# A small ViT block on one core: dense part in two halves of three token groups, memory term added in the attention bank, probabilities normalised by GpSimd

### Which function is being tuned?

```python
def reference(x, cls_tok, ...):
    h = _L0_tok_ref(x, L0_tok_W_proj, L0_tok_b_proj, L0_tok_pos_emb)
    h = jnp.concatenate([jnp.broadcast_to(cls_tok, (h.shape[0], 1, h.shape[2])), h], axis=1)
    h = h + _L0_attn_ref(_layernorm(h, axis=-1), ...)
    h = h + _L0_ffn_ref(_layernorm(h, axis=-1), ...)
    return h
...
            # attention: 4 heads of 64, causal within an image
            p = jax.nn.softmax(aw, axis=-1)
            attn = jnp.einsum('bhqk,bhkd->bhqd', p, v)
            sq = jax.nn.elu(q) + 1.0
            A_mem = jnp.einsum('bhsd,hde->bhse', sq, mem) / (jnp.einsum('bhsd,hdo->bhso', sq, z) + 1e-06)
            g = jax.nn.sigmoid(betas)
            out = g * A_mem + (1.0 - g) * attn
            out = out.transpose(0, 2, 1, 3).reshape(b, s, d)
            out = out @ Wo.T + bo
...
        # mixture of 8 experts, 2 for each token, at most C = 185 tokens each
        logits = jnp.clip(xf @ router_w.T, -CLAMP, CLAMP)
        top_v, top_i = jax.lax.top_k(logits, K)
        oh = (experts[:, None] == jnp.arange(E)[None, :]).astype(jnp.int32)
        pos = jnp.take_along_axis(jnp.cumsum(oh, axis=0) - 1, experts[:, None], axis=1)[:, 0]
        buf = jnp.zeros((E * C + 1, D), x.dtype).at[slot].set(xf[tokens])
        gu = jnp.einsum('ecd,efd->ecf', xb, w12)
        g, u = jnp.split(gu, 2, axis=-1)
        h = jax.nn.silu(g) * u
        yb = jnp.einsum('ecf,edf->ecd', h, w3).reshape(E * C, D)
```

### What was edited?

- Each group gets a 112th, padding column, and Q, K and the memory term's denominators are computed per half of three groups. The order of work on each engine is written out as a list instead of loops with lags; the attention of the first three groups stands between the second half's V, Q and K.
- The memory term: elu(q)+1 is multiplied by the spread inverse denominators on VectorE, and the product with the memory matrix (already multiplied by the gate) is added up in the PSUM bank that attention uses. ScalarE then copies that bank.
- GpSimd multiplies the probabilities by their inverse sums, adds the output bias to h (a one-row matmul did that before), splits the Q, K, V weights' low halves, and scales the V weights by 1 - gate.
- The router's gamma and beta are folded into its weights and a constant row. Exp of q is taken straight from PSUM.
- Scores use two banks instead of four. The loads of patches and weights are issued in another order, the embedding weights in three parts; 12 bf16 matmuls on a constant tile stand ahead of the first embedding in place of two on the loaded weights.

```diff
+TC = (GROUPS - 1) * GP + ROWS[-1] + ROWS[-1] % 2
+TP = GROUPS * GP
+HALVES = (slice(0, HALF_GROUPS * GP), slice(HALF_GROUPS * GP, TC))
+SPAN = [min(GP, TC - g * GP) for g in range(GROUPS)]
+WP_PARTS = 3
...
+        E_BANK, T_BANK, V_BANK, QK_BANK, MEM_BANK = (0, 1), 2, 3, ((4, 5, 6, 7), (6, 7, 6, 7)), 7
+        S_BANK = (4, 5)
+        PT_BANK, PV_BANK, WO_BANK = 0, 1, 6
+        XT_BANK, ROUTER_BANK = 2, 3
...
+            load_x(0)
+            sp.wait_ge(in_wp[0], 16)
+            load_x(1)
+            sp.dma_start(pos[:, :], pos_cls).then_inc(in_pos, 16)
+            sp.dma_start(bias[:, :], bias_rows).then_inc(in_pos, 16)
+            sp.wait_ge(in_wp[WP_PARTS - 1], 16)
+            load_x(2)
+            sp.dma_start(w_sb[:, 2, :, :], wqkvoT[:, 2, :, :]).then_inc(in_wv, 16)
+            sp.wait_ge(in_x[1], 16)
+            load_x(3)
+            sp.wait_ge(in_x[2], 16)
+            load_x(4)
+            sp.dma_start(w_sb[:, 0:2, :, :], wqkvoT[:, 0:2, :, :]).then_inc(in_wqk, 16)
+            load_x(5)
+            sp.wait_ge(in_wqk, 16)
...
+            def keep_warm(passes):
+                pe.wait_ge(warm_set, 1)
+                for n in range(passes):
+                    pe.matmul(bank[MEM_BANK][:, :], warm[:, 0:P], warm[:, :], start=True, stop=True)
...
+            def project_in(which, hf, m):
+                if m == 0 and which == 0:
+                    pe.wait_ge(hnT_lo_done, HALF_GROUPS * (hf + 1))
+                if m == 0 and hf == 0:
+                    pe.wait_ge(w_hi_done, which + 2)
+                    pe.wait_ge(w_lo_done, which + 2)
+                if hf == 1 and which == 0:
+                    pe.wait_ge(k_done, m + 1)
+                    if m == 1:
+                        pe.wait_ge(sqs_done, 2)
+                if hf == 1 and which == 1:
+                    pe.wait_ge(q_done, 2 + m + 1)
+                    pe.wait_ge(qexp_done, 2 + m + 1)
+                o, rows = bank[QK_BANK[hf][2 * which + m]][:, 0:width(hf)], slice(m * P, (m + 1) * P)
...
+            def spread(hf, m):
+                if m == 0:
+                    pe.wait_ge(denT_done, hf + 1)
+                else:
+                    pe.wait_ge(sqs_done, 2 * hf + 1)
+                pe.matmul(bank[MEM_BANK][:, 0:width(hf)], head_rows[:, m, :], denT[:, HALVES[hf]],
+                          start=True, stop=True).then_inc(spread_in_psum, 1)
...
+                if g % HALF_GROUPS == 0:
+                    pe.wait_ge(sqs_done, 2 * (g // HALF_GROUPS) + 2)
                 if g >= 1:
                     pe.wait_ge(ao_done, g)
+                for m in range(2):
+                    pe.matmul(bank[PV_BANK][:, m * R:(m + 1) * R], mem_bd[:, m, :], sqT[:, m, cols(g)],
+                              start=(m == 0), stop=False, skip_group_check=True)
                 for hd in range(HEADS):
                     rows = slice(HD * (hd % 2), HD * (hd % 2) + HD)
                     mm = pe.matmul(bank[PV_BANK][rows, (hd // 2) * R:(hd // 2 + 1) * R],
-                                   v_sb[0:R, g, hd * HD:(hd + 1) * HD], probsT[0:R, g % 2, hd, 0:R], start=True, stop=True)
+                                   v_sb[0:R, g, hd * HD:(hd + 1) * HD], probsT[0:R, g % 2, hd, 0:R], start=False, stop=True,
+                                   skip_group_check=True)
                 mm.then_inc(pv_done, 1)
...
-                pe.matmul(bank[WO_BANK][0:R, 0:D], ones_row[:, 0:R], bo_row[:, :], start=True, stop=False)
                 for k in range(2):
                     mm = pe.matmul(bank[WO_BANK][0:R, 0:D], aoT[:, g % 2, k, 0:R], w_sb[:, 3, k, :],
-                                   start=False, stop=(k == 1))
+                                   start=(k == 0), stop=(k == 1))
                 mm.then_inc(wo_done, 1)
...
+                o = bank[ROUTER_BANK][0:R, 0:EXPERTS]
+                pe.matmul(o, ones_row[:, 0:R], router_c[:, :], start=True, stop=False)
                 pe.wait_ge(xnT_done, g + 1)
                 for k in range(KD):
-                    mm = pe.matmul(bank[ROUTER_BANK][0:R, 2 * P:2 * P + EXPERTS], xnT[:, g % 2, k, 0:R],
-                                   router_sb[:, k, :], start=(k == 0), stop=(k == KD - 1))
+                    mm = pe.matmul(o, xnT[:, g % 2, k, 0:R], router_g[:, k, :], start=False, stop=(k == KD - 1))
                 mm.then_inc(logits_in_psum, 1)
...
-            memory_den()
-            pe.wait_ge(k_done, 4)
-            pe.wait_ge(mask_set, 1)
...
+            keep_warm(12)
+            embed(0)
+            embed(1)
+            embed(2)
+            turn_hn(0)
+            embed(3)
+            turn_hn(1)
+            value(0)
+            embed(4)
+            turn_hn(2)
+            embed(5)
+            project_in(QUERY, 0, 0)
+            project_in(QUERY, 0, 1)
+            project_in(KEY, 0, 0)
+            project_in(KEY, 0, 1)
+            value(1)
+            turn_hn(3)
             score(0)
+            value(2)
+            turn_hn(4)
+            denominators(0)
+            value(3)
+            turn_hn(5)
+            turn_den(0)
             score(1)
-            memory_turn()
-            memory()
-            for t in range(GROUPS + 7):
-                for lag, stage in ((6, route), (3, turn_probs), (4, project), (6, count), (5, turn_xn), (0, score), (3, attend)):
-                    if 0 <= t - lag < GROUPS and not (stage == score and t - lag < 2):
-                        stage(t - lag)
+            spread(0, 0)
+            value(4)
+            turn_probs(0)
+            project_in(QUERY, 1, 0)
+            spread(0, 1)
+            score(2)
+            value(5)
+            project_in(KEY, 1, 0)
+            turn_probs(1)
+            attend(0)
+            project_in(QUERY, 1, 1)
+            project(0)
+            project_in(KEY, 1, 1)
+            attend(1)
+            score(3)
+            denominators(1)
+            turn_probs(2)
+            turn_den(1)
+            project(1)
+            spread(1, 0)
+            attend(2)
...
+            project(5)
+            count(3)
+            turn_xn(4)
+            route(4)
+            count(4)
+            turn_xn(5)
+            route(5)
+            count(5)
...
             def exp_q(n):
-                m, hf = WIDE[n]
-                act.wait_ge(qneg_done, n + 1)
-                act.activation(qneg[:, m, half(hf)], qneg[:, m, half(hf)], ACT.Exp).then_inc(qexp_done, 1)
+                hf, m = n // 2, n % 2
+                act.wait_ge(q_in_psum, n + 1)
+                act.activation(qexp[:, m, HALVES[hf]], bank[QK_BANK[hf][m]][:, 0:width(hf)], ACT.Exp).then_inc(qexp_done, 1)
...
+            def copy_ao(g):
+                R = ROWS[g]
+                act.wait_ge(pv_done, g + 1)
+                if g >= 2:
+                    act.wait_ge(wo_done, g - 1)
+                act.activation(aoT[:, g % 2, :, 0:R], bank[PV_BANK][:, 0:2 * R].rearrange("p (m c) -> p m c", m=2),
+                               ACT.Copy).then_inc(ao_done, 1)
...
+            split_x(0)
+            split_wp(0)
+            split_wp(1)
+            split_wp(2)
+            gates_exp()
+            split_x(1)
+            split_x(2)
+            split_x(3)
+            split_w(2)
+            split_x(4)
+            copy_hnT(0)
+            split_w(0)
+            split_w(1)
+            split_x(5)
+            copy_hnT(1)
+            copy_v(0)
+            copy_hnT(2)
+            copy_q(0)
+            exp_q(0)
+            copy_q(1)
+            exp_q(1)
+            copy_k(0)
+            copy_k(1)
+            copy_hnT(3)
...
+            def elu_q(n):
+                hf, m = n // 2, n % 2
+                dve.wait_ge(qexp_done, n + 1)
+                then(dve.tensor_scalar(qexp[:, m, HALVES[hf]], qexp[:, m, HALVES[hf]], 1.0, None, ALU.min))
                 dve.wait_ge(q_done, n + 1)
-                dve.tensor_scalar(qneg[:, m, half(hf)], qT[:, m, half(hf)], 0.0, None, ALU.min).then_inc(qneg_done, 1)
-            for n, (m, hf) in enumerate(WIDE):
-                dve.wait_ge(qexp_done, n + 1)
-                dve.scalar_tensor_tensor(out=sqT[:, m, half(hf)], in0=qT[:, m, half(hf)], scalar=0.0,
-                                         in1=qneg[:, m, half(hf)], op0=ALU.max, op1=ALU.add).then_inc(sq_done, 1)
+                dve.scalar_tensor_tensor(out=sqT[:, m, HALVES[hf]], in0=qT[:, m, HALVES[hf]], scalar=0.0,
+                                         in1=qexp[:, m, HALVES[hf]], op0=ALU.max, op1=ALU.add).then_inc(sq_done, 1)
...
+            def scale_sq(hf, m):
+                dve.wait_ge(spread_in_psum, 2 * hf + m + 1)
+                dve.tensor_tensor(sqT[:, m, HALVES[hf]], sqT[:, m, HALVES[hf]], bank[MEM_BANK][:, 0:width(hf)], ALU.mult).then_inc(sqs_done, 1)
...
+                    dve.tensor_reduce(negmax[0:R, g, hh::2], bank[S_BANK[hh]][0:R, 0:2 * R].rearrange("p (h c) -> p h c", h=2),
+                                      AX_X, ALU.max, negate=True).then_inc(max_done, 1)
...
```

(215 more changed lines are left out.)

536 lines of the change are left out of this document (248 added, 288 removed).

### What does the profiler show before the change?

The page is one execution under the profiler, slowest core; times in us unless marked ns, Lnnn a source line. Parts: engine busy times, 40 slices in busy tenths (PEclk is TensorE's granted clock), DMA queues, the critical chain, the costliest instruction groups (busy, mean ns, idle before and its releaser), DMA issues.

```text
span 247.1 us, 3587 instructions
## 1 busy us (share of the span) xinstructions
PE 221.4 (90%) x1323; PEld 191.9 (78%) x1323; DVE 83.4 (34%) x283; ACT 76.2 (31%) x224; POOL 47.3 (19%) x46
## 2 busy tenths in 40 slices
PE   1979999899988985969999999999999999999970
PEld 0678899447655544459999999999999999999970
DVE  7478944435586444202211111111111111111120
ACT  3345235345352104023522232322222323222220
POOL 2103400000024336300004004022040040220404
PEclk9979999655796555699999999999999999999996
DMA  7947995410002112167429057095290680410101
GB/s 236 329 141 188 338 328 215 203 53 0 21 18 63 58 60 69 49 174 249 183 64 446 5 218 305 0 369 174 81 428 12 212 316 0 170 12 0 23 9 17
DMA packets 10331, 36.04 MB, mean 146 GB/s; under 512 B 3342, under 2 KB 6642, under 8 KB 8010
## 3 DMA queue, kind: packets, MB, share of 16 engines
q1 hardware_dynamic: 7546, 32.84, 36.5%
q0 software_dynamic: 2336, 2.13, 4.4%
q10 hardware_dynamic: 432, 0.85, 1.0%
HBM read 31.31 MB, written 5.35 MB: 148 GB/s over the span
## 4 chain that ended last, share of the span: by engine, by line
PE 75%; DMA 7%; DVE 6%; ACT 3%; POOL 3%; issue 3%; SPq 1%; POOLq 1%
PE bank L560 33%; PE bank L572 16%; DMA x_flat<-in 5%; PE bank L491 4%; PE bank L544 3%; PE bank L445 2%; PE bank L489 2%; PE bank L458 1%; PE bank L585 1%; PE bank L470 1%; POOL token_rows L1075 1%; PE bank L508 1%; PE bank L480 1%; PE bank L444 1%; POOL rstd L1067 1%
## 5 line engine op out<-in xcount | busy, mean ns | idle before, releaser
L560 PE MATMUL bank<-xb,w 128*128 128x185 f32 x512 | 91.4, 321 | 1.1 <-ACT xb L756 1.1
L560 PEld LDWEIGHTS bank<-xb,w 128*128 128x128 f32 x512 | 81.9, 190 | 1.6 <-issue 1.2
L1038 DVE TENSOR_TENSOR hid<-bank,sg 128x185 f32<-128x185 f32 x64 | 22.5, 351 | 113.5 <-ACT sg L768 113.5
L572 PE MATMUL bank<-hid,w 128*128 128x185 f32 x256 | 50.2, 319 | 0.0
L768 ACT ACTIVATE sg<-bank 128x185 f32<-128x185 f32 x64 | 20.9, 327 | 89.0 <-PE bank L560 89.0
L1092 POOL DMA_INDIRECT out<-yw,slot_token x16 | 23.8, 1490 | 118.4 <-ACT yw L788 109.1
L572 PEld LDWEIGHTS bank<-hid,w 128*128 128x128 f32 x256 | 42.1, 189 | 0.0
L1075 POOL DMA_INDIRECT token_rows<-rowbuf,dest x12 | 11.6, 969 | 18.6 <-DVE dest L997 16.7
L342 PE MATMUL bank<-wp_hi,x_hi 128*111 128x256 f32 x36 | 12.1, 337 | 1.9 <-DVE x_lo L844 1.8
L343 PE MATMUL bank<-wp_lo,x_hi 128*111 128x256 f32 x36 | 11.2, 311 | 0.0
L344 PE MATMUL bank<-wp_hi,x_lo 128*111 128x256 f32 x36 | 11.0, 307 | 0.0
(11 more groups left out here) (148 smaller groups left out, 263.5 us busy)
## 6 DMA issues: line engine op xcount, KB each, us to landing
w<-in SPq DMA_DIRECT2D x8, 2048.0 KB, 10.6
w<-in SPq DMA_DIRECT2D x8, 1024.0 KB, 4.8
x_flat<-in SPq DMA_DIRECT2D x6, 333.0 KB, 12.7
token_rows<-rows_in SPq DMA_DIRECT2D x1, 1728.0 KB
rows_in<-token_rows SPq DMA_DIRECT2D x8, 144.0 KB
w_sb<-in SPq DMA_DIRECT2D x1, 1024.0 KB, 12.2
wp_sb<-in ACTq DMA_DIRECT2D x2, 384.0 KB, 5.7
out<-h SPq DMA_DIRECT2D x5, 111.0 KB
```

Of the source, the lines that this page charges most:

```text
L560: mm = pe.matmul(o, w[:, part, k, :], xb[b][:, k, :], start=(k == 0), stop=(k == KD - 1))
L572: mm = pe.matmul(bank[YT_BANK[k]][:, 0:NS], w3[e % 2][:, fc, k * P:(k + 1) * P], hid[:, step % 4, :], start=(fc == 0), stop=(fc == FC - 1))
L1038: dve.tensor_tensor(hid[:, step % 4, :], bank[GU_BANK[step % len(GU_BANK)]][:, NS:2 * NS], sg[:, step % 2, :], ALU.mult).then_inc(hid_done, 1)
```

### What were the times without the change?

| what | value |
| --- | --- |
| time, median of 3 runs | 250.86 us (248.28 to 251.29) |
| span of the profiled execution | 247.1 us |
| TensorE busy | 221.4 us (90%) |
| VectorE / ScalarE / GpSimd busy | 83.4 / 76.2 / 47.3 us |
| first embedding matmul | 8.18 us |
| first score | 42.64 us |
| first transpose of the experts' part | 106.21 us |

### Did it help?

The kernel now needs 4.5% less time.

The changed kernel takes 238.80 us (median of 4 runs, 238.54 to 240.05) against 251.07 us before (248.28 to 252.51): 12.3 us less. The ratio is 0.955, with a 95% interval of 0.947 to 0.962.

The account below looks back on a forecast made before the run. The prediction took TensorE, at half clock, as the limit almost throughout the dense part (first 106.2 of 247.1 us). Its terms, 5.5 + 4 + 3 + 4 - 1 = 15.5 us, take 250.9 to 235.3 us; range 227 to 244.

Parts of the forecast that it names:

- The bias matmul: Output bias in the dense part: its matmul took 5.5 us on TensorE and becomes a GpSimd add off the path.
- The start: Embedding, beginning at 8.18 us: earlier warming and loads in order of need were expected to take 4 us less.
- Idle time: TensorE's idle time at the dense part's end: some 3 us less, as later groups reach the router earlier.
- The clock: TensorE in the dense part: denser work keeps the clock up in part of what ran at half speed, 4 us.
- What was added: Spreading of the denominators and the router's constant row in the dense part: about a microsecond more.
- The experts: The other 141 us of the profiled 247.1, behind the dense part: they stay as they are.
- Normalising on GpSimd: Softmax of each group: its chain lengthens by an estimated microsecond, hidden by other groups' work.
- the way to the other side: TensorE stands behind GpSimd's one queue, clock at half: 3 us stall for each of six groups, about 253 us; slower 0.03.

### Why was the prediction right, and where its steps were not?

The prediction said 235 us, in 227 to 244, and faster; the measured 238.8 us lies there. Its terms make 15.5 us, which is 235.4 from 250.9. Its direction and its ground held, several of its terms did not, and their errors partly cancelled: that the number came within 4 us is in part luck. Between the profiled executions (247.1 and 237.0 us) TensorE's busy time fell by 6.0 us and its idle time by 4.1.

**The main cause** is the order of the halves. The first three groups' attention now stands between the projections of the last three: the first score comes at 34.2 us instead of 42.6, and TensorE's clock is granted in full from there to 66 us, where before it was 0.66 on average between 42.6 and 80 us. With this order alone undone, all operations kept, the profiled execution took 243.0 us instead of 237.0. The part ahead of the experts grew from 94.4 to 102.1 us, 5.4 us of it by the same matmuls at a lower clock (0.53 between 48 and 56 us), and the experts took 1.6 us less. The second part is the bias matmul, below. The memory term in the attention bank, the folded router and the score banks were not undone one by one.

How much of the gain comes with the clock shows in one run of the kernel before: granted 0.922 over its span, it took 242.5 us, where the changed kernel at 0.921 on the same chip took 238.3 and 238.9. In its other runs whose clock was recorded the kernel before got 0.859 to 0.902; the changed kernel got 0.913 to 0.933 in all eight, and 0.871 to 0.909 with the order undone. So some 4 us remain at like clock, a rough figure, and the rest of the 12.3 us goes with the higher clock, which the order brings in most executions.

**The bias matmul, forecast at 5.5 us.** It had been busy that long before. Put back into the changed kernel it was busy 4.9 us and made the part ahead of the experts 4.7 us longer; the size was nearly right. The whole execution grew by only 3.0 us (240.0), as the experts then took 140.9 us instead of 142.6.

**The start, forecast at 4 us less: this step failed.** The last embedding matmul begins at 29.3 us before and at 29.5 after. The 12 warming matmuls end at 5.8 us, but the new list of loads holds requests back until earlier ones have landed. The second group's patches landed at 10.4 us and the bias rows at 14.0. VectorE could not take the first embedding from its bank until 15.0, and the third group's low half stands behind that in its order. TensorE waited 4.0 us in all for low halves of patches, against 1.8 before, with the clock at 0.79 from 8 to 24 us, against 0.89. The DMA engines were busy 0.56 of the first 24 us, against 0.72 before. With the five waits taken out of the loads the first score came at 31.4 us, against 34.4 in a repeat of the changed kernel, and the time was 235.8 us beside 238.3 on the same chip.

**Idle time, forecast at 3 us less at the end.** From 24 us to the experts TensorE's idle time fell from 9.3 to 5.9 us (stretch by stretch, length minus busy), 3.4 us. The size was right. Of it 2.3 us came from the last stretch, the rest from the middle.

**The clock, forecast at 4 us: right in kind, too small.** Groups of like size show it, first before, then after (busy, mean ns):

```profile
L491 PE MATMUL bank<-w_sb,x_flat 128*111 128x256 f32 (+1 forms) x24 | 10.3, 572 | 0.0
...
L458 PE MATMUL bank<-kT,qT 64*111 64x111 f32 (+1 forms) x48 | 4.9, 339 | 0.0
```

```profile
L514 PE MATMUL bank<-w_sb,x_flat 128*111 128x256 f32 (+1 forms) x24 | 8.5, 489 | 0.0
...
L470 PE MATMUL bank<-kT,qT 64*111 64x111 f32 (+1 forms) x48 | 3.6, 267 | 0.0
```

The output projection fell from 10.3 to 8.5 us, the memory products (same columns in smaller pieces) from 5.4 to 4.4, the scores from 4.9 to 3.6, the attention products from 4.8 to 3.7, the transposes of probabilities from 4.5 to 3.9, the mask from 2.8 to 2.1, the router from 4.3 to 3.9: 6.9 us in all.

The Trainium skill, "TensorE: Matmul & The Clock Gate", section "HAM oscillation — how this bites in real kernels", tells of a kernel whose clock falls again whenever TensorE waits for data between bursts, and advises ordering the loop so that it doesn't. The trace agrees in one place: behind the 2.42 us wait at 66 us the clock was at half for some 3 us. It does not in another: at the output projection of group 4 the clock fell to half both with that wait and, in the run that sent group 0's rows later and had no such wait, without it; there TensorE had waited nowhere more than 0.5 us since the first score.

**What was added, forecast at about 1 us: too small.** The router's constant row takes 2.4 us (12 matmuls of 8 columns) and the spreading in full fp32 3.1 instead of 2.4. Counting two one-hot rows instead of their sum takes 6.9 us instead of 4.7, a term that the prediction left out. That is 5.3 us of TensorE.

**The experts, forecast as unchanged: they took 1.7 us more.** Their code is the same, but they took 142.6 us instead of 140.9. Their first 6 us, before, after, and after with the bias matmul put back (the clock third from the right):

```profile
106.00:112.00 6.00, 4.70 (x28) 4.30 (x29) 0.70 (x2) 1.56 (x4) 0.00 (x0) 1.00 0.62 174
```

```profile
94.00:100.00 6.00, 4.47 (x16) 4.07 (x17) 0.35 (x1) 1.23 (x3) 0.00 (x0) 0.73 0.62 171
```

```profile
99.12:105.12 6.00, 4.91 (x29) 4.51 (x30) 0.70 (x2) 1.56 (x4) 0.00 (x0) 1.00 0.61 168
```

Ahead of them TensorE waited 1.65 us for the rows in the changed kernel, 0.85 us before and 0.35 us with the bias matmul put back, where the experts took 140.9 us again. That a shorter wait there would give the 1.7 us back was not tried by itself.

**Normalising on GpSimd, forecast as hidden.** For five groups it was. For group 4 it stood in GpSimd's queue behind group 0's row sends (two indirect transfers, 62.9 to 65.3 us), and TensorE waited 2.42 us. That is the way to the other side that the prediction named, GpSimd's one queue holding TensorE up, once instead of six times. With the sends moved behind the normalising the profiled execution took 232.6 us, with the normalising back on VectorE 232.6 as well: the one misplaced line cost about 4 us, beside the 10.1 us between the profiled executions before and after.

### What carries over to other kernels?

An engine at the limit can run the same instructions faster when another stage's work stands between them: the order of the halves alone was worth 5.4 us of busy time. Read the granted clock per stretch, not only the busy share, and price a reordering by the stretch that it moves into. Look also behind the stretch that was changed: what was won ahead of the experts came back in part as 1.7 us more in them. When work moves to an engine with a queue of its own, look at what stands directly ahead of each piece in that queue: a send that nobody waited for yet held up a multiplication that the busiest engine waited for. And when waits are put into a list of loads to give the first ones the bandwidth, look at the DMA share: it was 0.56 over the first 24 us, and without the waits the kernel took 2.4 us less.

### What did the runs show of the hardware?

The clock at half is no sign of an idle engine: in the kernel before, TensorE was busy 8.00 of 8 us between 56 and 64 us at 0.50, and in the execution without the waits in the loads 10.00 of 10 us between 56 and 66 us at 0.50. It also differs from run to run of one program: the kernel before took 242.5 us when granted 0.922 over its span and 251.9 us at 0.873. What it is about the second half's projections that kept the clock up is not separated by any run here.

GpSimd's new work can lengthen VectorE's. The timelines of the two engines in the changed kernel, VectorE first:

```profile
31.89 1.50 DVE L1026 SCALAR_TENSOR_TENSOR sqT<-qT,qexp 128x336 f32<-128x336 f32 x1
...
34.28 0.53 DVE L1026 SCALAR_TENSOR_TENSOR sqT<-qT,qexp 128x336 f32<-128x336 f32 x1
```

```profile
32.23 0.73 POOL L1265 TENSOR_TENSOR hb<-h,bo_rows 111x256 f32<-111x256 f32 x1
32.92 0.94 POOL L1271 TENSOR_TENSOR mem_bd<-mem_bd,gate 128x256 f32<-128x256 f32 x1
```

The same instruction took 1.50 us while GpSimd added the bias and scaled the memory matrix, and 0.53 us beside a copy of 0.18 and a conversion of 0.43 us. With the bias matmul put back and GpSimd's six additions gone, the first of the two took 0.54 us. The Trainium skill, "SBUF — State Buffer", section "Who interferes with whom", says that a VectorE instruction with two inputs in SBUF contends with a GpSimd instruction that reads SBUF; both inputs of this one lie there, and the trace agrees for the first of the two, with 0.97 us lost. Beside the short copy and conversion, which read SBUF as well, no loss is to be seen. What it costs in time was not tried.
